# Broadcasting the feed-forward row scales one head earlier in a two-layer tower kernel

## The chip, the cores and the metric

The kernel runs on the 8 cores of one Trainium2 chip. Each core computes half of the rows (256) of one of 4 sequences, with no exchange between cores: two cores share a sequence and both compute its first layer in full. The metric is the device time in microseconds of the slowest core.

## The reference, cut to what matters

A language-model tower of two layers: h starts as a relative position and time bias, and four blocks are added to it.

```python
h = tok(x)                                   # (4, 512, 512)
h = h + attn0(layernorm(h))                  # 16 heads, latent q and kv, causal
h = h + ffn0(layernorm(h))                   # weights fake-quantised per row, silu gate
h = h + attn1(layernorm(h))
h = h + ffn1(layernorm(h))                   # ternary weights, quantised relu^2

def _quant_dequant(v, axis):                 # of w_gate_up and w_down, per row
    scale = max(abs(v), axis, keepdims) / 127 ; scale = maximum(scale, 1e-8)
    q = clip(round(v / scale), -127, 127)
    return q * scale
def ternary_quantize(w):                     # of c_fc and c_proj
    scale = maximum(mean(abs(w)), 1e-5)
    return scale * clip(round(w / scale), -1, 1)
```

## The kernel before, in words

The program goes in six stages with a barrier of all engines between them: embedding (e), latent products (l), first attention (a), first feed-forward (f), second attention (b), second feed-forward (g). The change lies in the first attention. It runs over 16 heads, 0 to 15, and each head handles all 512 tokens in four tiles of 128.

Each engine has one written-out order. PE forms the latent query of the next head, the scores, the turned probabilities (`turn`), the values and the projection. DVE takes maxima (L1118), reciprocals (L1124), low parts of split operands (L1132 for the turned probabilities PTL, L1111 for the rope parts QPS) and the rotation. ACT takes exponents (L1220), high parts (L1209 for the turned probabilities, L1201 for the rope parts) and copies. POOL normalises (L1068), and after the four tiles of a head it takes the weights of head h + 2 apart (`split_weights`, L539 and L541, waiting for WQ; every second head also L550 and L552, waiting for WR).

SP issues all DMAs of the stage, head by head (`a_sync`): the query weights WQ of head h (L527), every second head the rope weights WR (L531), and then `weight_sync(eng, h)`, which feeds work of later stages that is spread over the heads:

- Feed-forward weights. FW is a ring of 3 buffers. Heads 0 to 5 take the row maxima of `w_gate_up` and `w_down` on DVE, five pieces a head (L868, `ring_load`, L800). DVE forms the scales and their reciprocals FSC at the start of head 6 (`SCALE_AT = 6`, `weight_scales`, the last instruction is L880, semaphore `fw_scale`). SP writes them to HBM in four small DMAs (L855, L856, `scale_scr`, semaphore `fw_scr`), and reads one row of them back into all 128 partitions (L859, tile SW, 1,664 KB, semaphore `fw_rows`). From head 7 on (`MULS_AT = 7`) POOL multiplies three transposed pieces a head by SW (`weight_mul`, L896). It does so after the normalisations of the head and ahead of `split_weights`. The first of them waits for `fw_rows`. DVE rounds them one head later (L901).
- Sums. From head 4 on (`SUM_AT = 4`) three pieces of `c_fc` or `c_projT` a head are loaded into a ring of 4 buffers in WVO (`sum_load`, L829) and ACT sums their magnitudes (`sum_act`, L835): the first piece of a head ahead of the last high part of the turned probabilities, the other two at the end of the head. `sum_load` i waits until ACT has summed i - 4.

`weight_sync(h)` loads the pieces that head h - 1 uses for its sums (`head_sums(h - 1)`) and those that POOL multiplies in head h - 1 (`head_pieces(h)`). For h = 7 `head_pieces` is empty, so that it has sum loads 6 to 8 and the four writes only. For h = 8 it has FW pieces 30 to 32, sum loads 9 to 11 and the broadcast.

At h = 16 the other row of scales is broadcast into SW (L863) for the first feed-forward.

Of the kernel before, what the change touches and what calls it, by code (L numbers as in the profile page):

```python
# [87 lines left out]
def tower_kernel(nc, a, out):  # L88
    ctx = ExitStack()
    with ctx:  # L90
# [685 lines left out]
        PEAKS, SCALE_AT, MULS = 5, 6, 3  # L776
        MULS_AT = NH - TURNED // MULS

        def ring_cols(i):

            if i < NATURAL:
                return D if i < T1 else CUT
            return CUT if i - NATURAL < KT * 4 else D

        def ring_load(eng, i):

            if i >= RING:
                eng.wait_ge(fw_used, i - RING + 1)
            if i < T1:
                src = a["w_gate_up"].rearrange("(p t) k -> t p k", p=P)[i]  # L790
            elif i < NATURAL:
                t, c = divmod(i - T1, 2)
                src = a["w_down"].rearrange("(p t) k -> t p k", p=P)[t][:, c * CUT:(c + 1) * CUT]
            elif i < NATURAL + KT * 4:
                k, c = divmod(i - NATURAL, 4)
                src = a["w1T"][k * P:(k + 1) * P, c * CUT:(c + 1) * CUT]
            else:
                k = i - NATURAL - KT * 4
                src = a["w2T"][k * P:(k + 1) * P, :]
            eng.dma_start(FW[:, i % RING, 0:ring_cols(i)], src).then_inc(fw_in[i % RING], 16)  # L800
# [6 lines left out]
        def head_sums(h):  # L807

            return range(max(0, SUMS_A_HEAD * (h - SUM_AT)), max(0, min(SUMS, SUMS_A_HEAD * (h + 1 - SUM_AT))))
# [4 lines left out]
        def vo_at(h):  # L814

            return (vo_ready[0], h + 1) if h < VO_POOL else (vo_ready[1], h - VO_POOL + 1)

        def sum_load(eng, i):

            eng.wait_ge(*vo_at(i % SRING))  # L820
            if i >= SRING:
                eng.wait_ge(gs_used, i - SRING + 1)
            if i < SUMS // 2:
                k, c = divmod(i, FF // D)
                src = a["c_fc"][k * P:(k + 1) * P, c * D:(c + 1) * D]
            else:
                k = i - SUMS // 2
                src = a["c_projT"][k * P:(k + 1) * P, :]
            eng.dma_start(WVO[:, i % SRING, :], src).then_inc(gs_in[i % SRING], 16)  # L829
# [7 lines left out]
        def head_pieces(h):  # L837

            if 1 <= h <= SCALE_AT:
                return range(PEAKS * (h - 1), PEAKS * h)  # L840
            return head_muls(h - 1)

        def weight_sync(eng, h):

            for i in head_pieces(h):
                ring_load(eng, i)
            for i in head_sums(h - 1):
                sum_load(eng, i)
            scr = [scale_scr[r:r + 1, c0:c1].rearrange("o (p t) -> (o p) t", p=P)
                   for r in range(2) for c0, c1 in ((0, ROWS1), (ROWS1, ROWS1 + ROWS2))]  # L850
            if h == SCALE_AT + 1:

                eng.wait_ge(fw_scale, 2)
                for r in range(2):
                    eng.dma_start(scr[2 * r], FSC[:, r, 0:T1]).then_inc(fw_scr, 16)  # L855
                    eng.dma_start(scr[2 * r + 1], FSC[:, r, T1:]).then_inc(fw_scr, 16)  # L856
            if h == SCALE_AT + 2:
                eng.wait_ge(fw_scr, 64)
                eng.dma_start(SW[:, :], scale_scr[1:2].to_broadcast([P, ROWS1 + ROWS2])).then_inc(fw_rows, 16)  # L859
            if h == NH:  # L860

                eng.wait_ge(fw_mul, TURNED)
                eng.dma_start(SW[:, :], scale_scr[0:1].to_broadcast([P, ROWS1 + ROWS2])).then_inc(fw_rows, 16)  # L863
# [40 lines left out]
        def head_muls(h):  # L904

            if h < MULS_AT:
                return range(0)
            return range(NATURAL + MULS * (h - MULS_AT), NATURAL + MULS * (h + 1 - MULS_AT))
# [143 lines left out]
        def a_sync(eng):  # L1052
            for h in range(NH):
                if h >= 2:

                    eng.wait_ge(wl_ready, h - 1)
                    head_weights(eng, h % 2, h)
                if h % 2 == 0 and h // 2 + 2 < PAIRS:
                    eng.wait_ge(rl_ready, h // 2 + 1)
                    rope_weights(eng, h // 2 + 2)  # L1060
                weight_sync(eng, h)
            weight_sync(eng, NH)
# [1455 lines left out]
```

## Time and profile before

| | us |
|---|---|
| median of 3 runs | 562.03 |
| lowest, highest | 549.65, 571.23 |
| the profiled execution | 556.44 |
| its slowest core's span (core 1) | 554.4 |
| its fastest core's span (core 4) | 538.5 |

The span goes from a core's first to its last instruction. Times in the rows below are microseconds from the start of core 1's span, unless ns is written. SPq is the queue of SyncE, which issues the DMAs; DVE is VectorE, ACT is ScalarE, POOL is GpSimd, PE is the matmul of TensorE and PEld its weight load. In brackets behind a row stands how long the engine was idle before it, and which instruction ended that idle time.

### The profile page before, as it was taken

Reading aid. Unit: us, or ns where it says so; the run is one execution under the profiler, and the core shown is the slowest. Engines: PE = TensorE matmul, PEld = TensorE weight load, DVE = VectorE, ACT = ScalarE, POOL = GpSimd, SP = SyncE. Lnnn points to the kernel's source line nnn. Section 1 sums busy time; section 2 is a strip of 40 time slices with the busy share of each in tenths; the row PEclk is TensorE's granted clock in tenths of the full one; section 3 lists DMA queues with packets and bytes.
Section 4 is the critical chain, followed back from the end, with each engine's and each line's share of the span. In section 5 each row is a group of like instructions: output and inputs, shape, how many; then the busy total and the mean of one; then the engine's idle time right before and its main releaser. Section 6 shows DMA issues by size and latency. Waiting matters only on the chain.

```text
span 554.4 us, 7941 instructions; the slowest of 8 cores (538.5 to 554.4 us)
## 1 busy us (share of the span) xinstructions
PE 459.6 (83%) x2748; PEld 337.3 (61%) x2748; DVE 378.1 (68%) x778; ACT 271.2 (49%) x586; POOL 211.2 (38%) x260
## 2 busy tenths in 40 slices
PE   0479978866999988979899889686968978999897
PEld 0134556555777767767777778533534558999473
DVE  2797625378888887787888866787683766576344
ACT  0636225624444456545555555343453486486153
POOL 5512124004343243367667655673332403222100
PEclk9999979999999999988999999989898987699999
DMA  3919582133344665925555433491000014252000
GB/s 103 301 47 269 158 251 71 44 71 106 109 124 109 172 177 94 245 77 132 145 150 150 135 129 115 162 305 37 0 1 0 1 40 153 76 157 72 1 1 38
DMA packets 38470, 62.76 MB, mean 113 GB/s; under 512 B 5664, under 2 KB 18976, under 8 KB 38176
## 3 DMA queue, kind: packets, MB, share of 16 engines
q1 hardware_dynamic: 36224, 61.21, 38.8%
q10 hardware_dynamic: 2208, 1.06, 0.7%
q8 instruction: 22, 0.36, 0.3%
q14 instruction: 16, 0.13, 0.1%
HBM read 58.56 MB, written 3.70 MB: 112 GB/s over the span
## 4 chain that ended last, share of the span: by engine, by line
PE 35%; DVE 32%; ACT 12%; DMA 6%; issue 4%; POOL 4%; ACTq 3%; PEldq 1%; SPq 1%; POOLq 0%; DVEq 0%; PEld 0%
DVE QPF L1102 5%; PE PS L1266 4%; PE PS L1268 3%; PE PS L1267 3%; PE PS L2140 3%; DVE QPS L1111 3%; DVE NMX L1118 3%; PE PS L1600 2%; DMA SW<-scale_scr 2%; ACT PR L1220 2%; PE PS L2128 2%; PE PS L428 2%; DMA GW<-in_c_projT 2%; PE PS L712 2%; DVE FAM L868 2%
## 5 line engine op out<-in xcount | busy, mean ns | idle before, releaser
L1068 POOL TENSOR_SCALAR PR<-PR,RSUM 128x128 f32<-128x128 f32 (+1 forms) x64 | 34.9, 552 | 94.5 <-DVE RSUM L1124 94.2
L1220 ACT ACTIVATE PR<-PS,NMX 128x128 f32<-128x128 f32 (+1 forms) x64 | 33.5, 526 | 56.6 <-DVE NMX L1118 56.5
L896 POOL TENSOR_TENSOR FW<-FW,SW 128x704 f32<-128x704 f32 (+1 forms) x27 | 44.2, 1663 | 6.8 <-DMA SW<-scale_scr 6.0
L988 POOL TENSOR_SCALAR GW<-GW,WSC 128x1024 f32<-128x1024 f32 x16 | 18.8, 1177 | 56.7 <-DMA GW<-in_c_fc 29.4
L1266 PE MATMUL PS<-OPS,QNH 128*128 128x128 f32 (+1 forms) x64 | 25.5, 399 | 17.2 <-ACT PR L1220 13.2
L2140 PE MATMUL PS<-VB,PT 128*128 128x33 f32 x256 | 34.6, 294 | 2.5 <-DVE RS L1987 2.5
L2140 PEld LDWEIGHTS PS<-VB,PT 128*128 128x128 f32 x256 | 34.4, 216 | 3.3 <-issue 3.3
L1209 ACT ACTIVATE PTH<-PS 128x256 fp32r<-128x256 f32 (+2 forms) x48 | 23.5, 489 | 25.7 <-PE PS L1325 25.5
L1132 DVE TENSOR_TENSOR PTL<-PS,PTH 128x256 fp32r<-128x256 f32 (+2 forms) x48 | 26.5, 553 | 8.0 <-ACT PTH L1209 7.5
L1118 DVE TENSOR_REDUCE NMX<-PS 128x1 f32<-128x128 f32 (+1 forms) x64 | 29.2, 477 | 0.1
L1102 DVE TENSOR_TENSOR QPF<-PS,TRIG 32x256 f32<-32x256 f32 x64 | 26.9, 421 | 2.0
L835 ACT ACTIVATE WVO<-WVO 128x512 f32<-128x512 f32 x32 | 20.0, 626 | 16.0 <-DMA WVO<-in_c_projT 10.1
L1266 PE MATMUL PS<-VOH,OTH 128*128 128x512 f32 x64 | 26.1, 408 | 2.0 <-DVE OTL L1140 2.0
L1325 PE MATMUL PS<-CST,PR 128*128 128x128 f32 x144 | 24.0, 276 | 3.0 <-DVE PTL L1132 2.9
L1976 DVE TENSOR_REDUCE NM<-PS 128x2 f32<-128x1024 f32 x16 | 19.5, 1219 | 10.1 <-PE PS L2116 10.1
L428 PE MATMUL PS<-MSK,TAB 128*32 128x512 bf16 x384 | 22.0, 381 | 4.3 <-DVE MSK L390 4.3
L1268 PE MATMUL PS<-VOH,OTL 128*128 128x512 f32 x64 | 25.5, 398 | 0.0
L1267 PE MATMUL PS<-VOL,OTH 128*128 128x512 f32 x64 | 25.3, 396 | 0.0
L1124 DVE RECIPROCAL RSUM<-SUM 128x1 f32<-128x1 f32 x64 | 9.1, 157 | 23.4 <-ACT PR L1220 23.1
L390 DVE TENSOR_SCALAR MSK<-EXB,CST 128x2048 bf16<-128x2048 bf16 x32 | 21.8, 746 | 4.1 <-ACT EXB L334 4.0
L1266 PE MATMUL PS<-PTH,OPS 128*128 128x256 f32 (+1 forms) x66 | 21.6, 327 | 3.4 <-DVE PTL L1132 3.4
L1266 PEld LDWEIGHTS PS<-OPS,QNH 128*128 128x128 f32 x64 | 12.7, 199 | 19.0 <-issue 14.6
(261 smaller groups left out, 1427.1 us busy)
## 6 DMA issues: line engine op xcount, KB each, us to landing
FW<-in_w_gate_up SPq DMA_DIRECT2D x22, 256.0 KB, 2.8
FW<-in_w1T SPq DMA_DIRECT2D x16, 352.0 KB, 3.3
WOT<-in_woT SPq DMA_DIRECT2D x16, 256.0 KB, 4.8
WVO<-in_c_fc SPq DMA_DIRECT2D x16, 256.0 KB, 5.8
WVO<-in_c_projT SPq DMA_DIRECT2D x16, 256.0 KB, 4.1
GW<-in_c_fc SPq DMA_DIRECT2D x8, 512.0 KB, 4.6
GW<-in_c_projT SPq DMA_DIRECT2D x8, 512.0 KB, 4.3
SW<-scale_scr SPq DMA_DIRECT2D x2, 1664.0 KB, 9.3
```

Of the source, the lines that this page charges most:

```text
L428: mm = eng.matmul(PS[32 * r:32 * r + 32, n % 2, :], TAB[:, part, q, :], MSK[:, q, r * S:(r + 1) * S], start=(q == 0 and part == 0), stop=( ...
L896: eng.tensor_tensor(w, w, piece_rows(i)[0], ALU.mult).then_inc(fw_mul, 1)
L1068: eng.tensor_scalar(PR[:, i, 0:(i + 1) * P], PR[:, i, 0:(i + 1) * P], RSUM[:, u, i:i + 1], 1.0, ALU.mult, ALU.mult).then_inc(pn_ready, 1)
L1102: eng.tensor_tensor(QPF[other:other + ROPE // 2, :], rope_psum(j)[r:r + ROPE // 2, :], TRIG[r:r + ROPE // 2, 1, q], ALU.mult).then_inc(qp_ ...
L1118: eng.tensor_reduce(NMX[:, u, i:i + 1], PS[:, bank, col:col + (i + 1) * P], AX, ALU.max, negate=True)\
L1132: eng.tensor_tensor(PTL[:, 0:i + 1, i * P:(i + 1) * P], PS[:, PTB, col:col + (i + 1) * P].rearrange("p (k q) -> p k q", q=P), PTH[:, 0:i + ...
L1220: eng.activation(PR[:, i, 0:(i + 1) * P], PS[:, bank, col:col + (i + 1) * P], ACT.Exp, bias=NMX[:, u, i:i + 1], accum_out=SUM[:, u, i:i + ...
L1266: eng.matmul(out, lhs[0], rhs[0], start=start, stop=False, skip_group_check=skip)
L1267: eng.matmul(out, lhs[0], rhs[1], start=False, stop=False, skip_group_check=skip)
L1268: return eng.matmul(out, lhs[1], rhs[0], start=False, stop=stop, skip_group_check=skip)
L1325: mm = eng.transpose(PS[:, PTB, col + k * P:col + (k + 1) * P], PR[:, i, k * P:(k + 1) * P], ident)
L2140: mm = eng.matmul(PS[:, 6 + m % 2, r * (HD + 1):(r + 1) * (HD + 1)], PT1[:, m % 3, r, c * P:(c + 1) * P], VB[:, c, hp, :], start=(c == 0), ...
```

## The change

In `weight_sync` the block of the row scales is moved to the head of the function. At h = 7 SP now waits for the scales first, issues the four small writes, waits for their landing and issues the broadcast of SW, and only then loads the ring pieces and sum pieces of that call. The broadcast at h = 8 is gone. The one at h = 16 is unchanged.

```diff
         def weight_sync(eng, h):
 
+            scr = [scale_scr[r:r + 1, c0:c1].rearrange("o (p t) -> (o p) t", p=P)
+                   for r in range(2) for c0, c1 in ((0, ROWS1), (ROWS1, ROWS1 + ROWS2))]
+            if h == SCALE_AT + 1:
+
+                eng.wait_ge(fw_scale, 2)
+                for r in range(2):
+                    eng.dma_start(scr[2 * r], FSC[:, r, 0:T1]).then_inc(fw_scr, 16)
+                    eng.dma_start(scr[2 * r + 1], FSC[:, r, T1:]).then_inc(fw_scr, 16)
+                eng.wait_ge(fw_scr, 64)
+                eng.dma_start(SW[:, :], scale_scr[1:2].to_broadcast([P, ROWS1 + ROWS2])).then_inc(fw_rows, 16)
             for i in head_pieces(h):
                 ring_load(eng, i)
             for i in head_sums(h - 1):
                 sum_load(eng, i)
-            scr = [scale_scr[r:r + 1, c0:c1].rearrange("o (p t) -> (o p) t", p=P)
-                   for r in range(2) for c0, c1 in ((0, ROWS1), (ROWS1, ROWS1 + ROWS2))]
-            if h == SCALE_AT + 1:
-
-                eng.wait_ge(fw_scale, 2)
-                for r in range(2):
-                    eng.dma_start(scr[2 * r], FSC[:, r, 0:T1]).then_inc(fw_scr, 16)
-                    eng.dma_start(scr[2 * r + 1], FSC[:, r, T1:]).then_inc(fw_scr, 16)
-            if h == SCALE_AT + 2:
-                eng.wait_ge(fw_scr, 64)
-                eng.dma_start(SW[:, :], scale_scr[1:2].to_broadcast([P, ROWS1 + ROWS2])).then_inc(fw_rows, 16)
             if h == NH:
```

## Rows read from the trace of the kernel before

**Rows 1.** The page: its head, the multiplication that reads SW, chain shares.
```profile
span 554.4 us, 7941 instructions; the slowest of 8 cores (538.5 to 554.4 us)
...
PE 35%; DVE 32%; ACT 12%; DMA 6%; issue 4%; POOL 4%; ACTq 3%; PEldq 1%; SPq 1%; POOLq 0%; DVEq 0%; PEld 0%
...
L896 POOL TENSOR_TENSOR FW<-FW,SW 128x704 f32<-128x704 f32 (+1 forms) x27 | 44.2, 1663 | 6.8 <-DMA SW<-scale_scr 6.0
```

**Rows 2.** Timeline of ACT, heads 6 to 11: start, duration, instruction [idle before].
```profile
220.70 0.62 ACT L835 ACTIVATE WVO<-WVO 128x512 f32<-128x512 f32 x1
...
223.20 0.60 ACT L1209 ACTIVATE PTH<-PS 128x512 fp32r<-128x512 f32 x1 [1.79 <-PE PS L1325]
...
227.49 0.37 ACT L1220 ACTIVATE PR<-PS,NMX 128x128 f32<-128x128 f32 x1 [1.17 <-DVE NMX L1118]
...
260.66 0.37 ACT L1220 ACTIVATE PR<-PS,NMX 128x128 f32<-128x128 f32 x1 [0.88 <-DVE NMX L1118]
...
290.14 0.37 ACT L1220 ACTIVATE PR<-PS,NMX 128x128 f32<-128x128 f32 x1 [0.49 <-DVE NMX L1118]
```

**Rows 3.** Timeline of POOL, heads 6 and 7.
```profile
223.21 0.51 POOL L539 TENSOR_SCALAR WH<-WQ 128x384 fp32r<-128x384 f32 x1 [2.13 <-DMA WQ<-wqk_scr]
...
228.24 1.59 POOL L1068 TENSOR_SCALAR PR<-PR,RSUM 128x128 f32<-128x128 f32 x3 [1.67 <-DVE RSUM L1124]
...
238.60 5.34 POOL L896 TENSOR_TENSOR FW<-FW,SW 128x704 f32<-128x704 f32 x3 [6.03 <-DMA SW<-scale_scr]
```

**Rows 4.** Timeline of DVE, ends of heads 6 and 7.
```profile
224.99 1.87 DVE L1111 TENSOR_TENSOR QPS<-QPF,QPS 64x256 fp32r<-64x256 f32 x2 [0.20 <-ACT QPS L1201]
...
239.01 3.40 DVE L1111 TENSOR_TENSOR QPS<-QPF,QPS 64x256 fp32r<-64x256 f32 x2 [0.20 <-ACT QPS L1201]
```

**Rows 5.** Timeline of PE at the start of head 8.
```profile
244.09 0.47 PE L1266 MATMUL PS<-OPS,QNH 128*128 128x512 f32 x1 [2.69 <-ACT PR L1220]
```

**Rows 6.** Windows of core 1: stretch, busy time per engine, PEclk, DMA share, GB/s.
```profile
246.00:252.60 6.60, 5.96 (x16) 4.80 (x17) 3.77 (x8) 2.34 (x6) 4.53 (x6) 0.50 0.55 148
```

**Rows 7.** Chain that ended last, in order of time: start, duration, what.
```profile
217.18 0.23 PE PS L1266
...
225.78 0.33 SPq L829
...
247.54 0.43 PE PS L1266
...
252.24 0.43 PE PS L1268
```

**Rows 8.** Timeline of SP, weight_sync of heads 7 and 8.
```profile
203.88 7.34 SPq L829 DMA_DIRECT2D WVO<-in_c_fc  x3
213.86 0.33 SPq L855 DMA_DIRECT2D scale_scr<-FSC  x1
...
215.18 0.43 SPq L856 DMA_DIRECT2D scale_scr<-FSC  x1
...
226.16 0.42 SPq L859 DMA_DIRECT2D SW<-scale_scr  x1
226.63 0.50 SPq L527 DMA_DIRECT2D WQ<-wqk_scr  x1
```

**Rows 9.** DMA issues at 213.95, 215.5, 225.9, 226.3, 226.8: last number is us to landing.
```profile
scale_scr<-FSC SPq DMA_DIRECT2D x1, 11.0 KB, 1.5
...
scale_scr<-FSC SPq DMA_DIRECT2D x1, 2.0 KB, 5.1
...
WVO<-in_c_fc SPq DMA_DIRECT2D x1, 256.0 KB, 7.1
...
SW<-scale_scr SPq DMA_DIRECT2D x1, 1664.0 KB, 12.3
...
WQ<-wqk_scr SPq DMA_DIRECT2D x1, 192.0 KB, 12.3
```

**Rows 10.** Second broadcast (L863), by line: us to landing.
```profile
DMA to landing us min/median/max: 6.3/6.3/6.3
```

More of the change, by code:

```diff
@@ L843, in weight_sync @@
         def weight_sync(eng, h):
[L845 to L848, printed above, removed]
             scr = [scale_scr[r:r + 1, c0:c1].rearrange("o (p t) -> (o p) t", p=P)
@@ L856, in weight_sync @@
                     eng.dma_start(scr[2 * r + 1], FSC[:, r, T1:]).then_inc(fw_scr, 16)
-            if h == SCALE_AT + 2:
                 eng.wait_ge(fw_scr, 64)
                 eng.dma_start(SW[:, :], scale_scr[1:2].to_broadcast([P, ROWS1 + ROWS2])).then_inc(fw_rows, 16)
+            for i in head_pieces(h):
+                ring_load(eng, i)
+            for i in head_sums(h - 1):
+                sum_load(eng, i)
             if h == NH:
```

## The prediction

> **What bounds the kernel now.** I read the page first [rows 1]. The slowest core spans 554.4 us, and the program took 556.44, 2.0 more. No engine bounds the whole: the chain that ended last goes through PE for 35% of the span and DVE for 32%. In the first attention each head passes from ACT (exponent) to DVE (reciprocal) to POOL (normalise) to PE (turn), then ACT and DVE (high and low part) to PE (values). Each engine runs its queue strictly in order, so one late item holds up the head. The broadcast of the row scales stands in that chain with 2% of the span, and the multiplication that reads it (L896) lost 6.0 us to it.
>
> Next I read each engine's timeline around heads 6 to 8 on core 1. Heads are told apart by the first exponent of each, L1220 on a 128x128 tile [rows 2]: head 7 starts at 227.49, head 9 at 260.66, head 11 at 290.14. Heads 7 and 8 take 260.66 - 227.49 = 33.2 us together. Heads 9 and 10, with the same muls and the same three sum pieces each, take 290.14 - 260.66 = 29.5. The difference of 3.7 us is what I take the present stall to cost. POOL stands idle for 6.03 us before its first mul at 238.60 [rows 3], but only part reaches the end. The muls then run from 238.60 to 243.94 beside the DVE low parts of the rope (L1111), and these two take 3.40 us instead of 1.87 one head before [rows 4]. Maxima and exponents of head 8 come late, PE stands for 2.69 us, and behind that the granted clock is 0.50, that is 1.2 and not 2.4 GHz, for 6.6 us [rows 5, 6]. In the chain, twelve matmuls of 0.43 us lie in that stretch (the first and last of them are shown), against 0.23 for the same kind at full clock [rows 7]: 12 x 0.20 = 2.4 us. So the 3.7 are about 2.4 of clock and 1.3 of lateness.
>
> At one place here the Trainium skill adds a reason. "GPSIMD Engine Reference", section "1. Specifications", says that GpSimd shares its SBUF interfaces with VectorE and contends with DVE instructions that have two SBUF inputs. By that rule the 3.40 against 1.87 is the price of mul and rope running together, and the trace agrees in direction. It would make an early mul collide with other DVE work too, which heads 9 and 10 already contain, so the sum is the same.
>
> **What moves.** No instruction is added or removed. SP issues the same five DMAs, and waits for the same two semaphores. Where it does so changes. Now [rows 8] SP reaches weight_sync(7) at 203.88 and starts the three sum loads (L829, pieces 6 to 8, for the sums that ACT takes in head 6), the last of them by 211.22. It then waits for the scales, issues the four writes from 213.86 to 215.61, then WQ and WR of head 8 and three FW pieces, and the broadcast only at 226.16, after the last sum load of weight_sync(8) (225.78 in the chain), which itself waits for ACT.
>
> After the change the wait for the scales stands ahead of sum loads 6, 7 and 8. The scales are finished at 213.8 in either kernel, since DVE's order is untouched. So:
>
> 1. Four writes, 213.86 to 215.61, as now. The first one took 1.5 us to land, the last one 5.1 us [rows 9]: 215.18 + 5.1 = 220.3. The new wait for all four ends there. What it holds: everything behind it on SP. Bounds for the last landing: 1.5 us after issue (the first write's row), so 216.7; above, 5.1 plus the same spread again, some 222. I take 220.3, since it is the very same transfer.
>
> 2. Broadcast issued at 220.3. Nothing is ahead of it then. The first broadcast took 12.3 us, but it landed 5.6 us behind the sum load ahead of it (issued at 225.78, and 225.78 + 7.1 = 232.9, against 226.16 + 12.3 = 238.5) [rows 7 to 9]. The second broadcast, with an idle queue ahead, took 6.3 us [rows 10]. I take 6.3: landed at 226.6. Bounds 5.6 and 12.3.
>
> 3. The queue serves in the order of issue: sum load, broadcast and WQ, issued one behind the other, landed at 232.9, 238.5 and 226.63 + 12.3 = 238.9 [rows 8, 9]. WQ took 0.5 us for 192 KB, so a sum load of 256 KB takes 0.7. Sum load 6 lands at 227.3, 7 at 228.0, 8 at 228.7; WQ and WR of head 8 (0.5 each) at 229.2 and 229.7; the three FW pieces by about 233.
>
> 4. ACT wants piece 6 at 220.70 [rows 2]. It waits there to 227.3, takes 0.7 for the sum, and comes to the last high part of head 6 (L1209, 128x512) at 228.0 instead of 223.20: **+4.8 us**. Behind it on ACT are the rope's high parts, for which DVE waits; behind DVE's low part is PE's values of head 6. Pieces 7 and 8 are wanted only behind those, and have landed. The stall is fully on the chain: in this stretch ACT had 1.79 us of idle time before 223.20, and that is used up in the sum.
>
> 5. POOL waits for WQ of head 8 already now, until 223.21. After: 229.2, four splits of 3.4 us together, free at 232.6. Its first normalise of head 7 is wanted at 228.24 + 4.8 = 233.0 [rows 3]. So it hides with 0.4 us to spare; every microsecond by which WQ is later than that is lost too.
>
> 6. PE has its values of head 6 next, behind scores that don't wait for ACT. So most of the 4.8 us becomes a gap on PE, some 4 us, longer than the 2.69 after which the clock went to half. I charge 1.5 us, between nothing and the 2.4 that such a stretch costs in head 8, because the head after the gap begins with values and scores on which less hangs.
>
> 7. The muls of head 7: POOL is free at 232.57 + 4.8 = 237.4, scales and pieces are there, and they run to 242.7 instead of 243.94. The 6.03 us are gone, and of them I give back the whole **3.7 us** worked out above. Bounds: 1.3 if the clock falls in head 8 all the same, 5.2 if DVE gets all of its 1.5 besides.
>
> Sum: 4.8 + 1.5 - 3.7 = **+2.6 us**, so 559.0 against the profiled 556.4. The median of the runs shown is 562.03, 5.6 above the profiled execution; the same step on it gives **564.6 us**. All else (later ring loads, the second broadcast, the layers behind) hangs on the heads and moves with them.
>
> **Rivals.**
>
> *Fast chain (chance 0.22).* The last write lands as soon as the first did: 216.7. Broadcast 223.0, piece 6 at 223.7, high part at 224.4, so +1.2 and a PE gap of under 1 us, no clock lost: 1.2 - 3.7 = -2.5, **559.5 us**. For it: the last write now has WQ, WR and FW right behind it in the queue, and these would be gone. Against: it lies in order ahead of them, and 5.1 us is measured. The Trainium skill speaks for this case. "DMA: Bandwidth & Descriptors", section "Anatomy of one DMA", puts one DMA at 2.0 us plus its bytes over 436 GB/s; by that rule the writes take 2.0 and the broadcast of 1.7 MB 5.9 us, an estimate that ends at 223.1. The trace bears it out for the broadcast (6.3) and not for the last write (5.1).
>
> *Slow queue (0.12), the one that ends slower.* The broadcast takes the 12.3 us of the first one, as all eight cores draw theirs at the same moment and loads stack up behind it. Piece 6 lands at 233.3, the high part starts at 234.0: +10.8, clock 2.4, less 3.7: +9.5, **571.5 us**. It decides over 2% (11.2 us) once the high part is more than 12.5 us late, a broadcast of 14 us. Against it: 5.6 us of real transfer in rows of before.
>
> *Same price (0.12).* Head 7 absorbs the gap, no clock is lost, and the move costs what it brings: 4.8 - 3.7 = +1.1, or the broadcast's wait hid other lateness of 1 us that now shows instead: **563 us**.
>
> My own case has 0.54, and its own range is 560 to 570.
>
> **Chances and range.** A measurement of this kernel can tell about 2% from no change. All rivals but the far end of the slow queue lie within that. With the spread of the three runs (549.65 to 571.23) on both sides, I give 0.05 for faster by over 2%, 0.86 for within 2%, 0.09 for slower. The range of 8 in 10 reaches from the fast chain less some 5 us of run spread to the slow queue plus 3: 554 to 575 us.
>
> **What would show it.** In the profile after: broadcast issued near 220 and not 226; ACT L835 waiting for DMA WVO some 6 to 7 us once in head 6; the wait of L896 for SW gone; a PE gap of about 4 us near 226 to 230, and the half clock moved from 246 to near 231. Wrong would be: piece 6 landed before 222 (fast chain), POOL L539 of head 8 later than 231 (more is lost than ACT's share), half clock at 246 as well (no 3.7 back), or an ACT wait of over 12 us.

## The result, and the profile after

| | before | after |
|---|---|---|
| median | 558.42 us (4 runs, one more than ahead of the prediction) | 566.93 us (4 runs) |
| lowest, highest | 549.65, 571.23 | 565.03, 568.64 |
| slowest core of the profiled execution | core 1, 554.4 us | core 2, 566.8 us |

The ratio is 1.023, with a 95% interval of 1.015 to 1.031. A second series, with 7 runs of the changed kernel and 16 of the one before, gave 1.013 (1.005 to 1.021). Some executions fall into a slower state, in which one die shows a granted clock of about 0.8 for a while: the ratios leave these runs out (the medians of all runs in the table stand at 1.015), and in the profiles of the experiments, some of which are of such executions, no core shows that clock within heads 6 to 8. The change makes the kernel slower by 1 to 2%. All four runs after it lie between the lowest and the highest of the four before, so this rests on the two intervals together and on the heads below.

The clearest measure is local. Take the first exponent of heads 6, 7, 8 and 9 of each core (L1220 before, L1219 after, the 128x128 tile) and the times between them. Medians over eight cores, in us:

| | head 6 | head 7 | head 8 | heads 6 to 8 |
|---|---|---|---|---|
| before | 13.9 | 15.1 | 16.6 | 45.6 (44.2 to 48.4) |
| after | 23.1 | 14.7 | 14.8 | 52.2 (49.9 to 55.9) |

So head 6 loses 9.2 us. Heads 7 and 8 together give back 2.5 (medians of each core's two heads: 31.9 before, 29.4 after), and 6.6 us stay lost. Timeline of ACT on core 2 after the change, first exponents of heads 6 to 9 and what lies between (start, duration, instruction, idle before):

```profile
221.77 0.37 ACT L1219 ACTIVATE PR<-PS,NMX 128x128 f32<-128x128 f32 x1 [0.80 <-DVE NMX L1117]
...
228.98 0.49 ACT L1208 ACTIVATE PTH<-PS 128x384 fp32r<-128x384 f32 x1 [0.60 <-PE PS L1324]
242.94 0.63 ACT L835 ACTIVATE WVO<-WVO 128x512 f32<-128x512 f32 x1 [13.46 <-DMA WVO<-in_c_fc]
243.57 0.58 ACT L1208 ACTIVATE PTH<-PS 128x512 fp32r<-128x512 f32 x1
247.44 0.37 ACT L1219 ACTIVATE PR<-PS,NMX 128x128 f32<-128x128 f32 x1 [1.19 <-DVE NMX L1117]
...
261.10 0.37 ACT L1219 ACTIVATE PR<-PS,NMX 128x128 f32<-128x128 f32 x1 [0.58 <-DVE NMX L1117]
...
276.43 0.37 ACT L1219 ACTIVATE PR<-PS,NMX 128x128 f32<-128x128 f32 x1 [0.93 <-DVE NMX L1117]
```

The sum L835 now stands 13.46 us for its piece; in [rows 2] it followed the high part without a wait. Over the eight cores this wait is 8.6 to 14.3 us, median 11.0. Timeline of SP on core 2, and then its DMA issues at 223.9, 229.1, 229.6 and 231.3 with the us to landing last:

```profile
222.54 0.33 SPq L851 DMA_DIRECT2D scale_scr<-FSC  x1
...
223.85 0.43 SPq L852 DMA_DIRECT2D scale_scr<-FSC  x1
228.99 0.32 SPq L854 DMA_DIRECT2D SW<-scale_scr  x1
229.41 1.66 SPq L829 DMA_DIRECT2D WVO<-in_c_fc  x3
231.12 0.52 SPq L527 DMA_DIRECT2D WQ<-wqk_scr  x1
```

```profile
scale_scr<-FSC SPq DMA_DIRECT2D x1, 2.0 KB, 5.1
...
SW<-scale_scr SPq DMA_DIRECT2D x1, 1664.0 KB, 9.8
...
WVO<-in_c_fc SPq DMA_DIRECT2D x1, 256.0 KB, 13.5
...
WQ<-wqk_scr SPq DMA_DIRECT2D x1, 192.0 KB, 13.7
```

Last write landed at 223.85 + 5.1 = 229.0, broadcast at 229.0 + 9.8 = 238.8, sum piece 6 at 229.4 + 13.5 = 242.9, WQ of head 8 at 231.1 + 13.7 = 244.8. The last is what POOL waits for, as its timeline shows:

```profile
244.88 0.51 POOL L539 TENSOR_SCALAR WH<-WQ 128x384 fp32r<-128x384 f32 x1 [15.12 <-DMA WQ<-wqk_scr]
...
248.25 1.54 POOL L1067 TENSOR_SCALAR PR<-PR,RSUM 128x128 f32<-128x128 f32 x3
251.83 0.70 POOL L1067 TENSOR_SCALAR PR<-PR,RSUM 128x512 f32<-128x512 f32 x1 [2.04 <-DVE RSUM L1123]
252.49 5.50 POOL L895 TENSOR_TENSOR FW<-FW,SW 128x704 f32<-128x704 f32 x3
```

What the change was to remove is gone: the muls follow the last normalise without any wait, against 6.03 us in [rows 3], and over the whole page L895 has no wait for SW left (compare the L896 row of [rows 1]):

```profile
L895 POOL TENSOR_TENSOR FW<-FW,SW 128x704 f32<-128x704 f32 (+1 forms) x27 | 44.9, 1692 | 0.5 <-DMA FW<-in_w1T 0.5
...
L835 ACT ACTIVATE WVO<-WVO 128x512 f32<-128x512 f32 x32 | 20.1, 627 | 28.6 <-DMA WVO<-in_c_fc 20.7
```

PE of core 2 is left without work for 10.78 us, and the granted clock is 0.50 for 10.3 us from 238 on; [rows 5] and [rows 6] had 2.69 and 6.6 one head later:

```profile
244.92 0.80 PE L1265 MATMUL PS<-PTH,OPS 128*128 128x512 f32 x1 [10.78 <-DVE PTL L1131]
```

```profile
238.00:248.30 10.30, 3.38 (x12) 3.09 (x12) 3.71 (x7) 4.12 (x14) 3.25 (x5) 0.50 0.94 276
248.30:262.00 13.70, 13.06 (x78) 11.02 (x78) 10.71 (x24) 8.22 (x24) 9.23 (x9) 1.00 0.08 31
```

Not all of the 12.4 us between the two profiled spans is the change. In the embedding, where the programs are the same, PE waited for a table; waits up to 130 us, before (core 1) and after (core 2):

```profile
PE PS L437 <- DMA POSF<-in_pos_w: 20.1, 1, 20.1
```

```profile
PE PS L437 <- DMA POSF<-in_pos_w: 31.3, 1, 31.3
```

The first exponent of head 0 stands at 123.7 us on core 1 before and at 132.8 on core 2 after, so 9 us of the difference of the profiles were there before the changed lines run. That start varies from core to core and run to run (123.6 to 134.3 us over the cores of these two profiles), and it is one reason why the ratio of whole runs is a coarse measure here. I read the experiments by heads 6 to 8, and give the ratio beside it.

### The profile page after: what moved, and what is told of

Same layout as the page of the kernel before. It is cut to its first block, busy times and chain, and to the rows that moved or that the text cites. A ratio compares the mean times of both kernels' runs of the same rounds, so it can differ in the third digit from the quotient of the medians.

```text
span 566.8 us, 7935 instructions; the slowest of 8 cores (544.7 to 566.8 us)
## 1 busy us (share of the span) xinstructions
PE 458.3 (81%) x2742; PEld 336.6 (59%) x2748; DVE 374.2 (66%) x778; ACT 271.2 (48%) x586; POOL 211.9 (37%) x260
## 4 chain that ended last, share of the span: by engine, by line
PE 41%; DVE 30%; ACT 11%; issue 4%; ACTq 4%; DMA 3%; POOL 3%; PEldq 1%; SPq 1%; POOLq 0%; DVEq 0%; PEld 0%
PE PS L2139 5%; PE PS L1265 5%; DVE QPF L1101 4%; PE PS L1267 4%; PE PS L1266 4%; ACTq L224 3%; PE PS L2127 3%; DVE QPS L1110 3%; DMA WVO<-in_c_fc 2%; DVE NMX L1117 2%; PE PS L1599 2%; ACT PR L1219 2%; PE PS L2115 2%; DVE QPF L1104 2%; PE PS L428 2%
## 5 line engine op out<-in xcount | busy, mean ns | idle before, releaser
L1219 ACT ACTIVATE PR<-PS,NMX 128x128 f32<-128x128 f32 (+1 forms) x64 | 33.5, 526 | 52.3 <-DVE NMX L1117 52.1
L895 POOL TENSOR_TENSOR FW<-FW,SW 128x704 f32<-128x704 f32 (+1 forms) x27 | 44.9, 1692 | 0.5 <-DMA FW<-in_w1T 0.5
L1265 PE MATMUL PS<-OPS,QNH 128*128 128x128 f32 (+1 forms) x64 | 25.6, 399 | 14.4 <-ACT PR L1219 10.3
L1265 PE MATMUL PS<-PTH,OPS 128*128 128x256 f32 (+1 forms) x66 | 22.3, 338 | 14.3 <-DVE PTL L1131 14.3
L835 ACT ACTIVATE WVO<-WVO 128x512 f32<-128x512 f32 x32 | 20.1, 627 | 28.6 <-DMA WVO<-in_c_fc 20.7
L2139 PE MATMUL PS<-VB,PT 128*128 128x33 f32 x256 | 33.2, 288 | 0.0
L437 PE MATMUL PS<-POSF,CST 128*128 128x512 f32 x8 | 6.3, 970 | 31.3 <-DMA POSF<-in_pos_w 31.3
```

What stands on the lines that cost most here:

```text
L895: eng.tensor_tensor(w, w, piece_rows(i)[0], ALU.mult).then_inc(fw_mul, 1)
L1219: eng.activation(PR[:, i, 0:(i + 1) * P], PS[:, bank, col:col + (i + 1) * P], ACT.Exp, bias=NMX[:, u, i:i + 1], accum_out=SUM[:, u, i:i + ...
L1265: eng.matmul(out, lhs[0], rhs[0], start=start, stop=False, skip_group_check=skip)
L2139: mm = eng.matmul(PS[:, 6 + m % 2, r * (HD + 1):(r + 1) * (HD + 1)], PT1[:, m % 3, r, c * P:(c + 1) * P], VB[:, c, hp, :], start=(c == 0), ...
```

## The experiments

Theories. T1: ACT's wait for sum piece 6 is the loss. T2: everything that lands behind the broadcast and is wanted in head 6 costs, WQ as well as the sum piece. Rivals: the wait of SP for scales and writes is the loss and not the bytes of the broadcast; the half clock of PE is the loss. In the diffs `write_scales()` is the wait for the scales and the four writes, `broadcast()` the wait for their landing and the DMA into SW, `pieces()` and `sums()` the two loops of loads in `weight_sync`. Medians over eight cores, in us ("ACT" is the wait for sum piece 6, "WQ" POOL's wait for WQ of head 8, "mul" its wait ahead of the first mul):

| kernel | head 6 | head 7 | head 8 | 6 to 8 | ACT | WQ | mul | broadcast to landing |
|---|---|---|---|---|---|---|---|---|
| before | 13.9 | 15.1 | 16.6 | 45.6 | 0 | 0.5 | 5.7 | 11.1 |
| after | 23.1 | 14.7 | 14.8 | 52.2 | 11.0 | 13.3 | 0 | 10.4 |
| e1, sums first | 13.4 | 21.1 | 14.9 | 49.4 | 0 | 9.5 | 0 | 10.4 |
| e4, writes early | 14.8 | 15.2 | 19.1 | 49.8 | 3.6 | 6.3 | 8.2 | 13.6 |
| e6b, part of the broadcast | 20.6 | 14.4 | 14.9 | 49.8 | 8.4 | 10.1 | 0 | 7.1 |
| e5, PE kept busy | 24.8 | 14.5 | 14.8 | 54.8 | 12.6 | 14.3 | 0 | 12.1 |
| e7, rows of an input | 23.1 | 14.8 | 14.9 | 52.8 | 11.3 | 13.0 | 0 | 10.0 |
| e9, the change again | 22.6 | 14.6 | 14.6 | 52.4 | 11.2 | 13.2 | 0 | 10.6 |
| e2, rows after WQ | 14.0 | 15.3 | 14.8 | 44.0 | 0 | 1.4 | 1.1 | 12.0 |
| e8, the same again | 14.4 | 15.0 | 14.7 | 43.9 | 0 | 1.8 | 1.0 | 12.0 |
| e3, rows after pieces | 14.1 | 15.9 | 15.1 | 45.3 | 0 | 1.4 | 4.5 | 15.7 |
| e10, one sum first | 14.4 | 14.9 | 15.9 | 45.2 | 0 | 1.9 | 4.2 | 14.8 |
| e11, before, PE kept busy | 14.4 | 13.8 | 19.8 | 47.5 | 0 | 1.9 | 7.2 | 13.2 |

### e1: the sum loads ahead of the moved block

```diff
-            if h == SCALE_AT + 1:
-                write_scales()
-                broadcast()
             pieces()
             sums()
+            if h == SCALE_AT + 1:
+                write_scales()
+                broadcast()
```

> The changed kernel, but at head 7 the three sum loads (pieces 6 to 8) go out first, as before, and only then come the wait for the scales, the four writes and the broadcast. WQ and WR of head 8 stay behind the broadcast. Theory 1 (the sum piece is the whole loss: ACT waited 12.6 to 13.5 us for it in the changed kernel): ACT's wait of head 6 is gone, head 6 is back at 14 us from 20 to 26, and the kernel is at or some 3 us below the one before. Theory 2 (all that lands behind the broadcast and is wanted in head 6 costs): WQ of head 8 lands at about 232 where POOL wants it at 221, so that POOL comes 6 to 9 us late to the normalisation of head 7; the heads 6 to 8 take 49 to 53 us together and the kernel is 3 to 6 us slower than before. I lean to theory 2.

Ratio 0.997 (0.984 to 1.011), where 3 to 6 us more were expected: 3.8 us are 0.7%, and the interval is too wide to show them or to exclude them. ACT's wait is gone and head 6 is back at 13.4, but heads 6 to 8 take 49.4, 3.8 more than before: more than half of the loss is still there. Waits of core 1:

```profile
POOL WH L539 <- DMA WQ<-wqk_scr: 14.0, 3, 9.2
```

POOL stands 9.2 us for WQ of head 8, the normalisation of head 7 comes 7.2 us (median) behind its first exponent instead of 0.8, and head 7 takes 21.1. T1 falls, T2 holds. The two waits lie side by side: removing one of them uncovers the other.

### e4: half of the change, the writes early and the broadcast in its old place

```diff
             if h == SCALE_AT + 1:
                 write_scales()
-                broadcast()
+                eng.wait_ge(fw_scr, 64)
             pieces()
             sums()
+            if h == SCALE_AT + 2:
+                broadcast()
```

> Half of the change: at head 7 the wait for the scales, the four writes and the wait for their landing stand ahead of the sum loads, but the broadcast stays in its old place in the call for head 8. Theory 1 and 2: the sum load of piece 6 goes out at about 220 and lands 1.5 to 3 us later with nothing large ahead of it, ACT waits 1 to 3 us; the loss is small (0 to 3 us) and most of the changed kernel's loss of 8 us is the transfer of the broadcast. Rival (the wait for scales and writes on SP is the loss): ACT waits over 6 us and the kernel is 5 us or more slower than before.

Ratio 1.003 (0.992 to 1.015). ACT waits 3.6 us for piece 6, a little over what was expected, so that 7.4 of the 11.0 us come with the broadcast. But the loss was underrated: heads 6 to 8 take 49.8, 4.2 over before. On cores 2, 3, 6 and 7 alone, whose granted clock was never 0.8 in this execution, they take 48.5, 2.9 over, with 2.0 us of ACT's wait. What had been overlooked is in the waits of core 1:

```profile
POOL WH L539 <- DMA WQ<-wqk_scr: 15.5, 3, 8.2
POOL FW L908 <- DMA SW<-scale_scr: 7.7, 1, 7.7
```

With SP's wait for scales and writes alone, POOL stands 6.3 us for WQ (median) instead of 0.5. The wait of the muls grows from 5.7 to 8.2, as the broadcast goes out 1.2 us later (counted from the start of head 6) and lands 13.6 us after its issue instead of 11.1. So the early writes cost by themselves. How much of the 6.6 us each half makes is not shown, since this kernel still has the muls' wait, which the whole change removes.

### e6b: 0.42 of the broadcast early, the rest in the old place

```diff
-                eng.dma_start(SW[:, :], scale_scr[1:2].to_broadcast([P, ROWS1 + ROWS2])).then_inc(fw_rows, 16)
+                eng.dma_start(SW[:, 0:2 * CUT], scale_scr[1:2, 0:2 * CUT].to_broadcast([P, 2 * CUT])).then_inc(fw_rows, 16)
...
+            if h == SCALE_AT + 2:
+                eng.dma_start(SW[:, 2 * CUT:], scale_scr[1:2, 2 * CUT:].to_broadcast([P, rest])).then_inc(fw_rest, 16)
```

> The changed kernel, with only the first 1408 of 3328 columns broadcast at the head of head 7's transfers (0.42 of the bytes); the rest goes out in the old place, for which the third mul of head 7 waits. If the wait in head 6 comes from the bytes of the broadcast, it lands in 4.5 to 5.5 us instead of 10.4, ACT's wait for sum piece 6 falls from 11 to 5 or 6.5 us, and head 6 from 23 to 17 or 18. If it comes from the wait for scales and writes and a fixed delay, ACT still waits over 9 us. The third mul waits for the rest some 3 to 6 us in head 7. Heads 6 to 8 together 49 to 51 us.

Ratio 0.989 (0.957 to 1.021). The landing takes 7.1 us instead of 10.4 and ACT's wait falls to 8.4 us, not to 5 or 6.5: the bytes matter, and less than was expected. 960 KB less save 3.3 us in the transfer and 2.6 in ACT's wait, 3.4 us for a megabyte; a line through the two medians, an estimate only, as the eight cores lie between 4.1 and 8.6 us, leaves 4.7 us for a broadcast of no bytes. The third mul waited for the rest on three cores, for 1.0 to 2.0 us, where 3 to 6 were expected. Broadcast of core 1, us to landing:

```profile
DMA to landing us min/median/max: 6.6/6.6/6.6
```

### e5: the changed kernel with PE kept busy through the gap

```diff
                 scores(h, u, 2)
+                if h == SCALE_AT + 1:
+                    eng.wait_ge(qp_prod, ROTATIONS * halves_by(h))
+                    for _ in range(34):
+                        eng.matmul(PS[:, QB, :], OPS[:, CH_, 0:P], OPS[:, KH, :], start=True, stop=True)
```

> The changed kernel, with 34 extra matmuls of 512 columns (7.8 us at 0.23 each) on PE ahead of the values of head 6, written to the bank that the values overwrite. They fill most of the PE gap of 6 to 12 us. Theory 1 (the wait for the sum piece is the loss, the clock adds to it): ACT's wait of 11 us stays, the granted clock stays at 1.00 or is low for less than 4 us instead of 10.2, and the heads 6 to 8 take 50.5 to 51.5 us together instead of 52.2: the clock's share of the 6.6 us lost there is 1 to 2. Theory 2 (most of it is the clock): they fall below 49. Theory 3 (the half clock fell on work with nothing hanging on it): 52 and no change.

Ratio 1.006 (1.000 to 1.012). First a window of core 1 of the changed kernel, then the same stretch here:

```profile
232.40:242.70 10.30, 3.96 (x13) 3.67 (x14) 3.21 (x9) 4.88 (x16) 3.80 (x6) 0.50 0.95 257
```

```profile
240.00:256.00 16.00, 13.47 (x66) 10.68 (x65) 7.09 (x16) 7.56 (x22) 6.95 (x9) 1.00 0.74 207
```

The low clock inside heads 6 to 8 falls from 10.2 us to 3.4 (median) and to none on this core. Nothing gets shorter by it. Heads 6 to 8 are longer, since ACT's piece happened to come later in this execution (12.6 against 11.0). Without ACT's wait head 6 is 24.8 - 12.6 = 12.2 us here and 23.1 - 11.0 = 12.1 in the changed kernel; heads 7 and 8 are 14.5 and 14.8 against 14.7 and 14.8. That is nearest to theory 3. On the three cores that had no low clock at all, heads 6 to 8 less ACT's wait are 40.1 to 41.0 us, against 40.8 to 42.6 over the cores of the changed kernel (median 41.2): the half clock cost about 0.5 us. In the window of the changed kernel above, which begins inside the gap, PE had 3.96 us of work in 10.3.

### e7: the same broadcast, read from an input

```diff
-                eng.dma_start(SW[:, :], scale_scr[1:2].to_broadcast([P, ROWS1 + ROWS2])).then_inc(fw_rows, 16)
+                src = bass.AP(a["w_gate_up"].tensor, 0, [[0, P], [1, ROWS1 + ROWS2]])
+                eng.dma_start(SW[:, :], src).then_inc(fw_rows, 16)
```

> The changed kernel, but the broadcast at head 7 reads 3328 values of an input tensor instead of the scales just written (the first feed-forward then has wrong scales; the bytes and the access pattern are the same). Question: why does this broadcast take 9.3 to 11.2 us where the one at the end of the stage takes 6.3 to 6.6. If it is the memory just written, 6.3 to 7 us here and ACT's wait falls by 3 to 4 us. If it is the time and company in which it runs (engines at work in SBUF, loads behind it), it stays at 9.5 to 11 us. I lean to the second.

10.0 us (median; 7.8 to 11.0 over the cores) against 10.4, ACT's wait 11.3 against 11.0. That the memory was just written is not why this broadcast takes longer than the one at h = 16 (6.3 to 6.6 us on seven cores of the changed kernel, 9.8 on the other). That leaves when and in what company it runs. One difference in company stands in the timeline of SP, here of core 1 of the changed kernel at h = 16:

```profile
364.51 0.33 SPq L862 DMA_DIRECT2D SW<-scale_scr  x1
371.02 0.38 SPq L1623 DMA_DIRECT2D WB<-in_wqkv  x1
```

Behind that broadcast nothing is issued for 6.5 us, until it has landed; behind the moved one the first sum load follows after 0.4 us, and WQ after some 2 to 4. Whether these loads lengthen it was not tried, and the cause stays open.

### e9: the change again

> The changed kernel itself, once more, beside many runs of the one before. Its ratio of 1.023 came from four runs against four, and 9 us of the difference of the two profiles lie ahead of head 0, where the programs are the same. In heads 6 to 8 the profiles differ by 6.6 us (medians of eight cores). If that is all, the ratio here is 1.008 to 1.014; if the change costs anywhere else too, it is 1.02 or more. Heads 6 to 8: 51 to 53 us again.

Ratio 1.013 (1.005 to 1.021), heads 6 to 8 at 52.4. 6.6 us of 563 are 1.2%; the heads can account for the ratio of this series, and the rest of the 1.023 of the first may lie in the waits ahead of head 0, which no run isolates.

### e2, e8 and e3: where the broadcast could go instead

```diff
+            if h == SCALE_AT + 2:
+                broadcast()
             pieces()
             sums()
             if h == SCALE_AT + 1:
                 write_scales()
-            if h == SCALE_AT + 2:
-                broadcast()
```

This is e2 and e8, against the kernel before. In e3 `broadcast()` stands between `pieces()` and `sums()`.

> The kernel before, but in the call for head 8 the broadcast goes out first, behind WQ and WR of head 8 and ahead of the FW pieces and the sum loads. The writes stay behind the sum loads of head 7. Nothing that head 6 wants stands behind the broadcast. Broadcast issued at about 220 to 222, landed 10 us later at 230 to 232 (the changed kernel's 9.8 to 11.1 us), FW pieces at 233 to 235, sum piece 9 at 236 against a want at 234.7. Theory 1 and 2 both: no wait in head 6, POOL's wait in head 7 is cut from 6 us to under 2.5, ACT waits 1 to 3 us in head 7; heads 6 to 8 take 43 to 45 us instead of 45 to 48, the kernel 1 to 3 us below the one before. Rival (the broadcast costs in any place what it takes from the queue): no gain, heads 6 to 8 at 46 us or more.

> The same kernel as the one with the broadcast behind WQ and WR of head 8, with more rounds. There heads 6 to 8 took 44.0 us against 45.6 before (medians of eight cores), and the ratio was 0.994. Expected: 43.5 to 44.5 us again, granted clock 1.00 all through heads 6 to 8, ratio 0.993 to 0.999.

e2 gave 44.0 us for heads 6 to 8 and a ratio of 0.994 (0.984 to 1.004), e8 43.9 and 0.990 (0.957 to 1.022). The broadcast lands 12.0 us after its issue, where 10 was expected, and still early enough: the muls wait 1.1 us instead of 5.7, the granted clock is at 1.00 through heads 6 to 8 on all cores of both runs but one of e8, where it was low for 2.3 us, and head 8 falls from 16.6 to 14.8. ACT waits 2.4 to 4.3 us in head 7 for piece 9 on seven cores of e2, and head 7 is about as long as before (15.3 against 15.1). Waits of core 1 in e2, the core with the shortest heads 6 to 8 (42.3 us):

```profile
POOL WH L539 <- DMA WQ<-wqk_scr: 4.1, 2, 3.5
ACT WVO L835 <- DMA WVO<-in_c_fc: 3.3, 2, 1.7
```

Of these, the 3.5 us are for WQ of head 7, ahead of head 6, and the 1.7 are in head 8: this core waits neither for WQ of head 8 nor for piece 9. In these heads the kernel beats both others, by 1.6 and 8.2 us. For the whole kernel the gain is not shown: both intervals hold 1.

> The kernel before, but in the call for head 8 the broadcast stands between the three FW pieces and the sum loads, so that it no longer waits for ACT's sums. Issued at about 220 instead of 226, behind 1.4 MB of WQ, WR and FW; landed at 234 to 236 against 238.5. POOL's wait falls from 6 us to 2 to 4; sum piece 9 lands behind it at 236 to 238, ACT waits 2 to 4 us for it in head 7. Heads 6 to 8 take 44 to 47 us; the kernel the same as before within 2 us.

Ratio 1.008 (0.996 to 1.021), 45.3 us. With three FW pieces of 352 KB ahead, the broadcast lands 15.7 us after its issue and POOL waits 4.5, over the 2 to 4 that were expected; nothing is won.

### e10: one sum load ahead of the broadcast

```diff
+            if h == SCALE_AT + 2:
+                sum_load(eng, 9)
+                broadcast()
+                pieces()
+                sum_load(eng, 10)
+                sum_load(eng, 11)
```

> The kernel before, in the call for head 8: one sum load (piece 9, which ACT wants first), then the broadcast, then the FW pieces and the other two sum loads. With the broadcast right behind WQ and WR, ACT still waited 2.9 to 3.3 us for piece 9 in head 7. Here that wait is gone; POOL waits 0.5 to 2 us for scales or its first piece. Heads 6 to 8 together 42.5 to 43.8 us against 43.9 to 44.0 there and 45.6 before. Ratio 0.990 to 0.998. Rival: PE had slack for ACT's 3 us, and it stays at 44.

A miss: 45.2 us, ratio 0.994 (0.987 to 1.001). With the one load of 256 KB ahead of it the broadcast lands 14.8 us after issue instead of 12.0, POOL waits 4.2 us, and on six of the eight cores the clock falls in these heads again. In the changed kernel too the first sum piece landed 3.3 to 4.1 us behind the broadcast on five cores (0.7 to 1.8 on three), and most of those behind it 0.6 to 0.8 us apart. I had priced such a load at 0.7.

### e11: the kernel before with PE kept busy

```diff
+                if h == SCALE_AT + 2:
+                    eng.wait_ge(qp_prod, ROTATIONS * halves_by(h))
+                    for _ in range(9):
+                        eng.matmul(PS[:, QB, :], OPS[:, CH_, 0:P], OPS[:, KH, :], start=True, stop=True)
                 scores(h, u, 2)
```

> The kernel before, with 9 extra matmuls (2.1 us at 0.23 each) on PE ahead of the third scores of head 8, in the gap of 2.1 to 2.9 us after which the granted clock fell to half for 3.4 to 6.8 us. Question: what the half clock cost there; the prediction took 2.4 us on core 1. If it cost that, head 8 falls from 16.6 us (median) to 14.5 to 15 and heads 6 to 8 from 45.6 to 43.5 to 44. If, as in the changed kernel with PE kept busy, nothing hangs on it, head 8 stays at 16 to 17 with a clock of 1.00. In that case the lateness of POOL's muls and splits is the cost.

Inconclusive. The broadcast landed later in this execution (13.2 us against 11.1) and the muls waited 7.2 against 5.7, so head 8 is longer whatever the clock does. Three cores had no low clock and took 44.5, 45.8 and 46.6 us for heads 6 to 8, no clear gain over 45.6. Cores 0 and 1 of this execution waited the same 6.8 us for the muls: core 0, with 6.8 us of low clock, took 49.0 and core 1, with none, 46.6. One pair of cores points to a cost and does not show it, so what the half clock cost in the kernel before stays open.

## Why the prediction was right or wrong, point by point

The direction was right, and the measured time lies within the range: +2.6 us or 564.6 us were forecast, and 566.93 measured. That the two totals lie so close is partly luck: the forecast stood on a median of 562.03, which one more run brought down to 558.42. The size of the step was short: 6.6 us are lost in heads 6 to 8, and the whole was 1.3 and 2.3% slower in two series, where +0.5% was forecast. Whether it is over or under the 2% that the chances speak of is not decided, as 2% lies in both intervals. Of the signs of being wrong that were named, two came: POOL L539 of head 8 started later than the limit of 231 (17.9 us after the first exponent of head 6; it was 18.3 to 23.9 on the eight cores), and ACT's wait was over 12 us on three of the eight.

- **What bounds the kernel, and the order of the queue.** Right. The stall moved from POOL in head 7 to ACT in head 6, at the instruction named, and on core 2 POOL was through with WQ just in time (its first normalise starts at 248.25, 0.8 behind the first exponent as before). Step 5 held on four cores only: on the other four the first normalise of head 7 comes 1.8 to 3.1 us behind the exponent instead of 0.8, so WQ was late too. e1 shows what step 5 warned of: behind the sum piece stands WQ, with nearly the same price.
- **Step 1, the last write.** Right on core 2, with 5.1 us, which is the longest of the eight cores (2.3 to 5.1, median 3.9); on most cores the term was too large, which hid a part of what steps 2 and 3 fell short. The fast chain with 1.5 us for the last write did not come on any core.
- **Step 2, the broadcast.** Mis-sized. 6.3 us were taken from the broadcast at h = 16 because of its empty queue. The moved one took 9.3 to 11.2 us, median 10.4, with an empty queue ahead of it, but with loads right behind it, which the one at h = 16 had not (e7), and at 0.42 of the bytes 7.1 (e6b). The prediction's estimate of 5.9 us comes from the fit in the Trainium skill, "DMA: Bandwidth & Descriptors", section "Anatomy of one DMA", which is given there for DMAs that GpSimd issues, while SP issues these. It agrees with the 6.3 us at h = 16 and not with the 10.4.
- **Step 3, what lands behind it.** Mis-sized for the first piece: 4.1 us behind the broadcast on core 2, over 3 us on five of eight cores, where 0.7 was forecast; on the other three it was 0.7 to 1.8. The order of landings held.
- **Step 4, ACT.** Forecast as a wait of 6.6 us and a loss of 4.8; measured 11.0 and 9.2 (medians). With steps 2 and 3 at their measured size, 6.6 + (9.8 - 6.3) + (4.1 - 0.7) = 13.5 us, the 13.46 of core 2. The working was right and its two transfer times were short; this is the larger part of what the sum missed.
- **Step 6, the clock.** Wrong in effect: the gap and the half clock came, longer than forecast, but e5 puts the cost of the clock at about 0.5 us, not 1.5. By the windows PE was busy for only 3.38 of the 10.3 us at half clock on core 2.
- **Step 7, what is given back.** 2.5 us (medians) against 3.7; core 1 by itself went from 33.2 to 30.8. The heads 9 and 10 of one core are no measure of all eight: on cores 2 and 5, heads 7 and 8 took 30.8 and 30.5 us before, and little could be won. In all, 9.2 lost and 2.5 given back make about the 6.6, where 4.8 + 1.5 and 3.7 made 2.6. How much of it is clock is open (e11).
- **The rivals.** The slow queue came nearer than its 0.12: the broadcast did not take 12.3 us, but the piece behind it came 13.5 us after issue. Its total of +9.5 us is nearer to the 6.6 measured than the +2.6 of the main case. Its reason, loads that stack up, fits e10 and e3, and no run shows it.

## What to carry to other kernels

A block moved forward in a DMA queue costs what is late behind it, and that is judged by when the next consumers want their pieces, not by the wait that is removed: here 5.7 us on POOL with slack behind it were traded for 11.0 us on ACT with none. A queue should block on a semaphore only after it has issued everything that is wanted soon; here that place is behind WQ and WR of the next head. Price a large transfer by one that ran in the same stage and with the same company, and expect that the first small load behind it can land microseconds later than its bytes suggest, as here on five of eight cores.

## What the runs showed of the hardware

- The same broadcast of 1,664 KB took 9.3 to 11.2 us in the middle of the attention and 6.3 to 6.6 at its end (seven of eight cores, 9.8 on the other), both with an empty queue ahead. In the second profile of the same kernel (e9) it was 9.1 to 12.4 and 6.5 to 9.4. Its source is not the cause (e7).
- A load of 256 KB landed up to 4.1 us behind a broadcast, and with one ahead of a broadcast the broadcast landed 2.8 us later after its issue than without (e10 against e2), while most loads behind the first landed 0.7 us apart. The cause was not looked for further.
- Half the clock on TensorE for 10 us, in the wake of 6 to 12 us without work, cost about 0.5 us here (e5). PE was busy for 3.4 of the 10.3 us of core 2 at that clock, so little could be lost to it.
